# 58 products on constants in TensorE's order, in the last quarter of a two-layer metaformer kernel

### Which function is being tuned?

```python
# layer 0
x = x + _L0_conv_ref(_ln_c(x), ...)   # 1x1 expand 96->576, silu, 3x3 depthwise, silu, gate, 1x1 project
t = _to_tokens(x)
t = t + _L0_ffn_ref(_ln_t(t), W1, b1, W2, b2)      # 96->384->96, relu, operands rounded to fp8
x = _from_tokens(t, x)
# layer 1
x = x + _L1_conv_ref(_ln_c(x), ...)   # 1x1, group norm, gelu, four axial shifts with 1x1 and gelu, norm, 1x1
t = _to_tokens(x)
t = t + _L1_ffn_ref(_ln_t(t), W1, b1, W2, b2)
x = _from_tokens(t, x)
```

### Which lines change?

A new family `warm` with 58 steps is put into TensorE's list, every 300 units from 64007 to 81107. Each step waits for the last image's layer 0 (met at its place) and issues one product on constants, 32 columns of the centering weights against the 56 first columns of the same buffer, repeated 7 times, into partitions 96 to 127 of the first ring bank, which no step of the last image's remaining work reads. The last real step in TensorE's list stands at 77490, so 13 of the 58 come behind it.

```diff
     "PE": {
+        "warm": (
+            (), (), (), (), (),
+            (64007, 64307, 64607, 64907, 65207, 65507, 65807, 66107, 66407, 66707, 67007, 67307, 67607, 67907, 68207, 68507, 68807, 69107, 69407, 69707, 70007, 70307, 70607, 70907, 71207, 71507, 71807, 72107, 72407, 72707, 73007, 73307, 73607, 73907, 74207, 74507, 74807, 75107, 75407, 75707, 76007, 76307, 76607, 76907, 77207, 77507, 77807, 78107, 78407, 78707, 79007, 79307, 79607, 79907, 80207, 80507, 80807, 81107,),
+        ),
...
 LEAD = {
-    1: ("load_x", "reload_x", "center_a", "var_a", "rstd_a", "fetch_a", "norm_a", "x_plus", "save_s", "expand 0", "expand 1", "dw 0 1"),
+    1: ("warm", "load_x", "reload_x", "center_a", "var_a", "rstd_a", "fetch_a", "norm_a", "x_plus", "save_s", "expand 0", "expand 1", "dw 0 1"),
...
+        def keep_warm(o):
+
+
+            rhs = CEN[:, 0:WW].unsqueeze(1).to_broadcast([128, ROWS, WW])
+            for j in range(0, o.shape[0], QUAD):
+                mm(rows(o[j:j + QUAD, 0:TW]), CEN[:, 0:QUAD], rhs, start=True, stop=True)
+
...
+            elif name == "warm":
+
+                pe.wait_ge(sem["layer0_done"], NPR * NIMG)
+                keep_warm(ring[0][C:128, :])
```

### What does the profiler show before the change?

One profiled execution on the slowest core, in us unless ns is written; L12 is line 12 of the kernel. 1 busy time (PEld: TensorE's weight loads), 2 busy tenths in 40 slices (PEclk: granted clock), 3 DMA queues, 4 the chain that ended last, 5 costly groups with the idle time before them and its releaser, 6 DMA issues.

```text
span 864.1 us, 20552 instructions; the slowest of 8 cores (843.5 to 864.1 us)
## 1 busy us (share of the span) xinstructions
PE 730.6 (85%) x8346; PEld 334.4 (39%) x8346; DVE 641.1 (74%) x1109; ACT 530.0 (61%) x934; POOL 37.0 (4%) x58
## 2 busy tenths in 40 slices
PE   6697849999999999899698898999888987667754
PEld 3132413354455344346353335444433443212222
DVE  6599985998976689998856899899673367461436
ACT  5543541355885445698957745498867458575347
POOL 7500000000000000000000000000000000000000
PEclk9699978888888899999989999999999998889877
DMA  4543323025443376234424673232347412146115
GB/s 94 130 121 82 100 53 88 25 61 126 102 97 66 101 178 133 65 73 105 73 41 120 157 194 76 35 67 59 84 103 181 108 43 44 44 99 145 27 36 134
DMA packets 60194, 79.33 MB, mean 92 GB/s; under 512 B 11178, under 2 KB 59755, under 8 KB 60100
## 3 DMA queue, kind: packets, MB, share of 16 engines
q1 hardware_dynamic: 59156, 77.38, 38.6%
q10 hardware_dynamic: 944, 0.63, 0.3%
HBM read 35.22 MB, written 9.83 MB: 52 GB/s over the span
## 4 chain that ended last, share of the span: by engine, by line
DVE 19%; PE 18%; DMA 14%; SPq 7%; issue 4%; ACT 3%; POOL 0%; POOLq 0%; DVEq 0%; ACTq 0%
DVE conv L1553 7%; PE b_banks L1314 3%; DMA r_b<-rstd_row_b 3%; PE bank L1187 3%; PE sums_b L1255 3%; DMA shifted<-g 3%; PE bank L1105 3%; PE b_banks L1105 2%; SPq L1058 2%; DMA r_b<-rstd_row_d 2%; SPq L1062 2%; DVE hidden L1605 2%; DMA r_a<-rstd_row_a 1%; DVE xn L1597 1%; DMA r_b<-rstd_row_c 1%
## 5 line engine op out<-in xcount | busy, mean ns | idle before, releaser
L1553 DVE SCALAR_TENSOR_TENSOR conv<-mid,w_dw,conv 128x1568 f32<-128x1568 f32 x160 | 291.3, 1845 | 1.7
L1187 PE MATMUL bank<-phases_on,w_toeplitz 128*32 128x392 f32 x768 | 78.6, 540 | 14.9 <-DMA phases_on<-phases 14.8
L1442 ACT ACTIVATE hidden<-b_banks 128x1176 f16<-128x1176 f32 x64 | 74.1, 1157 | 26.9 <-PE b_banks L1105 25.9
L1105 PE MATMUL bank<-xc_a,w_exp 128*32 128x392 f32 x672 | 79.7, 555 | 11.8 <-DVE xc_a L1529 9.7
L1105 PE MATMUL bank<-conv,w_proj_gated 128*32 128x392 f32 x720 | 87.7, 518 | 1.6 <-DVE x_and_squares L1577 1.6
L1225 PE MATMUL bank<-conv,w_proj_gated 128*32 128x392 f32 x240 | 87.5, 519 | 0.0
L1314 PE MATMUL b_banks<-shifted,w_combo 128*32 128x392 f32 x768 | 76.5, 511 | 11.8 <-DMA shifted<-g 11.7
L1105 PE MATMUL b_banks<-xn,w_q 128*32 128x392 fp8e5 x768 | 54.5, 367 | 36.2 <-DVE xn L1597 18.4
L1448 ACT ACTIVATE hidden<-hidden 128x1176 fp8e5<-128x1176 f16 x64 | 75.9, 1189 | 12.4 <-DVE hidden L1605 12.4
L1187 PE MATMUL bank<-phases,w_toeplitz 128*32 128x392 f32 x768 | 78.4, 519 | 1.6 <-ACT phases L1380 1.3
L1372 ACT ACTIVATE mid<-bank 128x392 f32<-128x392 f32 x84 | 40.8, 499 | 61.1 <-PE bank L1105 54.1
(11 more groups left out here) (176 smaller groups left out, 1112.4 us busy)
## 6 DMA issues: line engine op xcount, KB each, us to landing
phases_on<-phases SPq DMA_DIRECT2D x128, 101.5 KB, 2.3
shifted<-g SPq DMA_DIRECT2D x64, 149.6 KB, 2.7
x_in<-in_x SPq DMA_DIRECT2D x64, 147.0 KB, 3.2
shifted<-g SPq DMA_DIRECT2D x32, 199.5 KB, 2.9
x_plus_norm<-x_in SPq DMA_DIRECT2D x32, 147.0 KB, 2.6
r_b<-rstd_row_c SPq DMA_DIRECT2D x32, 147.0 KB, 3.8
r_b<-rstd_row_b SPq DMA_DIRECT2D x32, 147.0 KB, 3.0
r_b<-rstd_row_d SPq DMA_DIRECT2D x32, 147.0 KB, 3.1
```

What stands on the lines that cost most here:

```text
L1105: last = mm(o[j:j + QUAD, :], weights[:, j:j + QUAD], x, start=start, stop=stop)
L1187: last = mm(ring[bank][32 * p:32 * p + 32, 0:TW], TWZ[:, (3 * g + dx) * 2 + r % 2, :], phase_rows(EB if r < 2 else FB, p, QH, dx), start=( ...
L1442: f(Y16[t % 2][:, :, :], PB[:, 0:NHC, 0:TW], ACT.Copy).then_inc(sem["up_evacuated"], 1)
L1553: v.scalar_tensor_tensor(out=acc, in0=src, scalar=WDW[:, k, j:j + 1], in1=acc, op0=ALU.mult, op1=ALU.add).then_inc(convolved, 1)
```

### How fast was the old version?

| | |
|---|---|
| time, median of 3 runs | 862.02 us (856.9 to 866.42) |
| profiled execution | 866.02 us; span of its slowest core (4) 864.1 us, of the 8 cores 843.5 to 864.1 us |
| busy, share of the span | TensorE (PE) 85%, VectorE (DVE) 74%, ScalarE (ACT) 61%, GpSimd 4% |
| mean granted TensorE clock, by core | 0.909 to 0.950; core 4: 0.910 |
| chain that ended last, whole span | DVE 19%, PE 18%, DMA 14%, SyncE's DMA issue 7% |
| the same chain from 700 us on, largest | PE b_banks L1105 10.3%, DMA shifted 7.0%, PE b_banks L1314 6.9%, PE sums_b L1255 6.2% |
| PE busy in 640:660, 660:680, 680:700 | 17.56, 18.41 and 17.85 us of 20, clock 1.00 |
| PE busy in 800:820, 820:840 | 14.73 and 10.69 us of 20, clock 0.83 and 0.78 |

### What happened to the run time?

The edit cost 0.63% of the run time.

With all 58 products the kernel took 864.63 us (median of 19 runs, 858.84 to 878.95) against 862.02 us before (19 runs). The ratio is 1.0063, 95% interval [1.0039, 1.0086]: a small loss, clear of noise. In some executions of every kernel the cores of one die show a lower granted clock for a time and take longer (in the profiled one of the kernel before 0.81 on cores 4 and 5, from 136 to 299 us); the ratios leave these executions out, the medians do not. The profiled execution took 864.12 us, its slowest core (7) had a span of 862.2 us.

A forecast was written before the change was run, and what follows sets the result against it. TensorE was taken as in order and mostly waiting in the last quarter, so any gain could only be clock. Terms -2 + 1 + 2 = +1 us gave 862.5 us, 8 times in 10 between 852 and 871 us.

The forecast's parts named there:

- No change beyond 1%: Whole kernel: time within 1% of before, chance 0.68; faster by over 1% 0.17, slower by over 1% 0.15.
- 2 us gained by the clock: Last 120 us: a clock held throughout would give back 7 us; a third of that, 2 us, was counted.
- 1 us lost in the queue: TensorE's in-order queue: about 1 us lost where an added product delays ready work in its own quarter.
- 2 us lost at the end: After the last real product at 860.08 us: thirteen products end at 864.4 to 868.7, some 2 us later.
- the price of a product: One 392-column fp32 product at full clock: about 0.33 us of its quarter, 19 us for all 58.
- the step on the clock: TensorE's last part: a product runs when its neighbour ends, leaving the wait open, so long waits and clock falls stay.
- The price of the half clock: On the chain: 24 combination products take 3.35 us at half clock against 2.18 us later at full clock.

### Why the prediction came out in range, and where it was off

**The main cause of the measured time: 13 of the 58 products stand behind the last real step and keep the program open.** In the trace of the changed kernel the last output tile's down products begin at 851.67 us and the last addition at 853.76 us, but TensorE multiplies constants until 861.97 us, and the program ends at 862.2 us. From the start of ScalarE's last evacuation to the end the cores need 4.0 us without these 13 products and 8.8 us with them, 4.8 us more, which is 0.56% of 859 us, a typical time of the kernel before; the kernel became 0.63% slower [0.39, 0.86]. The work from about 700 us up to that evacuation took 143.6 us with all 58 and 144.7 us before, so the loss is not there. With the 13 products taken out and the other 45 left in, the end came 4.0 us after that evacuation again and the ratio was 0.998 [0.994, 1.002]. With only the 13 in, it came after 9.0 us and the ratio was 1.004 [0.999, 1.008], which by itself would also allow no loss.

**The forecast.** No change beyond 1%, 862.5 us, a net of +1 us: 2 us gained by the clock, 1 us lost in the queue, 2 us lost at the end. Measured was a loss of 0.63%, about 5.4 us of 859. The direction and the place of the largest loss were right, and so was that the change stays within 1%. That 862.5 us lies near the measured median owes something to luck: the terms add up to 863.0 us, the net loss was some five times the forecast one, and the price of a product, the loss at the end and the step on the clock were off.

**The price of one product was half of what it is.** It was read as 0.33 us, from groups of three fp32 records that start 0.33 us apart, taken for whole products. But an fp32 product shows as two records that start 0.33 us apart: 58 products gave 116 records, and such a group is half of a set. At full clock one takes 0.66 us of its quarter, the 58 of them 38 us, not 19. In the queue this is seen where a product falls between row sums, which use the same quarter (timeline of the kernel with 45 products, start us, us, what):

```profile
721.83 5.49 PE L1266 MATMUL sums_b<-x_and_squares,row_select 128*32 128x196 f32 x32 [0.32 <-ACT x_and_squares L1447]
727.16 0.82 PE L1126 MATMUL bank<-centering 128*32 128x392 f32 x2
727.82 2.32 PE L1266 MATMUL sums_b<-x_and_squares,row_select 128*32 128x196 f32 x13
```

The row sums wait from 727.16 to 727.82 us, 0.66 us. The Trainium skill, in "FP8 and Floating Point Precision", section "TensorE Precision Notes", counts four passes through the array for true fp32. By an estimate from that figure one product is 4 x 392 columns at 2.4 GHz, 0.65 us; the trace agrees with its 0.66 us.

**The loss at the end was mis-sized with it.** Thirteen products were to take 4.3 us at full clock and 8.6 us at half, some 2 us beyond the old end. The last 25 of their 26 records took 8.4 us at full clock and up to 10.9 us where the clock was low at first. It did not stay low: in the changed kernel's trace the stretch 850:855 had 0.66 and the next one, filled by constants, 1.00. On all 16 cores of the two traces with the 13 products the granted clock was full at the end, and on all 32 cores of the four traces without them it was at half. The same sum with 0.66 us for a product, 860.08 + 8.6 us, ends 4.6 us behind the old end, and 4.8 us were measured, not 2.

**That the falls of the clock would stay was wrong.** The step was that a product runs when its neighbour ends and leaves the wait open, so that the long waits stay and the clock falls as before. The waits stayed open but got shorter: TensorE's longest idle time in the last part was 7.3 to 7.6 us in the kernels without full products there and 5.5 us with one in each place, and its idle times of over 1 us added up to 36 to 38 us and to 27 us. And the clock fell less: from about 700 us to the last evacuation the cores spent 50 us at half clock in the kernel before and in the one whose 45 products had only 8 columns, 27 us with 45 full products, 29 us with all 58, and 1 us with three products in each place. The Trainium skill says of the default state that it "is throttled, and activity releases the throttle" ("TensorE: Matmul & The Clock Gate", section "What's actually happening"); the four numbers agree with it.

**That the gain by the clock is small was right, for another reason.** Some 23 us less at half clock moved the same stretch of work from 144.1 to 143.8 us, within the error. By the parts it is a balance: the one with the first shifted combinations went from 27.3 to 25.6 us, the one with the row sums from 38.5 to 39.6 us (39.7 with all 58), and the last 63 us did not move. In this last part 7.6 us less at half clock (23.7 us before, 16.1 with all 58) brought nothing that shows. The price of the half clock had been read from 24 combination records that took 3.35 us on the chain, against 2.18 us at full clock. In that trace the clock was at half only for the first 2.3 of the 3.35 us, so the pair understates what half clock costs; that the gain still came out small is no merit of that term. With three products in each place there was next to no half clock left and the stretch took 155.9 us; that 2 us of constants stand ahead of ready work too often is the likely reading, not taken apart wait by wait. With 8 columns in each place the row-sum part stayed at 38.5 us, so what costs there is the length of a product and not its place in the queue. Each of these times is from one execution of each kernel. How the 1 us in the row sums and the missing gain in the last part split into clock and queue on each wait was not taken further apart.

### What carries over to other kernels?

In this kernel products that nobody waits for still set the end of the program: whatever fills an engine must stop ahead of that engine's last real step, and a list made by a fixed stride has to be cut there. A higher granted clock is no gain by itself; ask how much of the time at half clock the chain spends on TensorE, and set against it what the fillers cost in the in-order queue at their full length, all passes of an fp32 product counted. Here nearly halving the time at half clock was worth, with the fillers' own cost taken off, about 1 us of 859 or less, and 8 to 11 us of constants at the tail cost 4.8.

### What did the hardware show that was not expected?

Work in only one quarter of the array, 45 products of 0.66 us spread over about 150 us, cut the time at half clock from 50 to 27 us, although TensorE still idled up to 5.5 us at a time. Whether the added work or the shorter waits did it was not separated. On the slowest core of each run the granted clock of the stretch 820:840 was 0.83 with them, 0.66 with 8-column products and 1.00 with three products per place. And at full clock products in the last quarter ran beside those in the other three without moving them: in the kernel with three per place groups of three real fp32 records kept their 0.33 us spacing with a filler's record beside each.

```profile
747.81 0.53 PE L1109 MATMUL b_banks<-g,w_l 128*32 128x392 f32 x3
747.85 0.49 PE L1127 MATMUL bank<-centering 128*32 128x392 f32 x1
748.13 0.53 PE L1109 MATMUL b_banks<-g,w_l 128*32 128x392 f32 x3
748.18 0.49 PE L1127 MATMUL bank<-centering 128*32 128x392 f32 x1
748.46 0.53 PE L1109 MATMUL b_banks<-g,w_l 128*32 128x392 f32 x3
```
